# Causal attention in a decoder layer: the exponentials of a head as three operations, one per PSUM bank

## The chip, the cores and the metric

The kernel runs on one core of one Trainium2 chip. The core has five engines that run side by side and meet only at semaphores: TensorE (PE in the profile; PEld is its loading of weights), VectorE (DVE), ScalarE (ACT), GpSimd (POOL) and SyncE (SP), which issues DMAs. The metric is the device time of one execution in microseconds (us), as the median of several runs.

## The reference

One decoder layer over x of 4 x 512 x 512: causal self-attention with a low-rank key and value path, cross-attention to a context with a top-54 selection, and a mixture of eight experts, each followed by a layer norm. The change touches the self-attention alone:

```python
q = (x @ Wq).reshape(B, S, HEADS, HEAD_DIM).transpose(0, 2, 1, 3)      # 4, 16 heads, 512, 32
c_kv = x @ Wkv_down
k = (c_kv @ Wk_up) ...;  v = (c_kv @ Wv_up) ...
# rotary turn of 24 of the 32 columns of q and k
scores = jnp.einsum('bhqd,bhkd->bhqk', qf, kf) * scale
scores = jnp.where(causal, -jnp.inf, scores)
weights = jax.nn.softmax(scores, axis=-1)
out = jnp.einsum('bhqk,bhkd->bhqd', weights, v)
```

## The kernel before

The program is three stages, one behind the other: self-attention (A), cross-attention (B) and experts (C). Each engine has its own instruction list, in an order written out by hand.

**Stage A** treats four batches. Every list of steps (A_PE, A_ACT, A_DVE, A_POOL, lines 86 to 109) holds the work of one batch `b` and, woven into it, the preparation of the next one (`nxt`: transposes of x, projections, rotary turn, first scores of heads 0 to 4). TensorE runs its list as a hardware loop over b = 0, 1, 2 and then once, without the preparation, for the last batch. ScalarE and VectorE write b = 0 out, loop over b = 1, 2 and write the last batch out.

A head is computed twice on TensorE. **First scores** (`bq`, `max`; lines 984 and 986) give rows of queries; VectorE takes the row maxima from them (`nmf`, L1547), which are transposed (`mT`, L994) and copied into the operand `qcT` (L1557), so that the **second scores** (`bk`, lines 1006 and 1008) come out with keys in the partitions and the maximum subtracted already. Of the causal half only four pieces are computed, for key tiles t = 0, 1, 2, 3 with 512, 384, 256 and 128 columns, each followed by a 128-column matmul that adds the mask. `OFF` (line 50) puts them into three PSUM banks: t=0 in the first, t=1 and t=3 together in the second, t=2 in half of the third, 1280 columns in all (`st_ps`). There is one such buffer for all heads.

ScalarE then computes the **exponentials** (`exp`, L1260) of all 1280 columns in one operation into `pf`, which has room for two heads. For 12 of the 16 heads (`HALVED`) ScalarE rounds them to f16 (`hi`, phi, a copy at L1211) and VectorE or GpSimd takes the remainder (`lo`, plo, L1561 or L782); TensorE multiplies both halves with the values (`pv`, L1025 to L1027). For heads 3, 7, 11 and 15 it multiplies pf in f32 (L1022). ScalarE copies the result out of its bank (`osb`, L1211), VectorE divides by the row sums (L1569, L1570).

**The ring around the change**: TensorE's `bk` of head i waits for `exp_done` of head i-1 before its first matmul and adds one to `st_ready` after its last; ScalarE's `exp` of head i waits for that one and for the buffer in pf (head i-2's values or low half), and adds one to `exp_done`. The counts start at FREE = 16, put there by GpSimd at the program's start, and other waiters use them too: the copies of q, k and maxima for the next batch (L1211, L1536, L1557) wait until heads of this batch are through, and SyncE waits for the last.

In the lists, `exp.9` of ScalarE stands ahead of `pv.7 k0.2 hi.9 exp.10 pv.8`, and TensorE has `pv.7 k0.2 bk.10 pv.8 q0.3 k0.3 bk.11`; k0.3 writes the bank that ScalarE's `pv.8` copy empties. Later TensorE has `pv.11 bk.14 pv.12 bqn.2 bk.15 pv.13`, and ScalarE `exp.13 pv.11 hi.13 exp.14 pv.12 hi.14 exp.15`. Between `exp.14`'s and `hi.14`'s places in the last batch ScalarE also rounds a weight of stage B (`wqw`, line 1304), and VectorE takes its remainder ahead of `lo.14` (line 1631).

## Time and profile before

| what | us |
|---|---|
| three runs | 1641.68, 1644.14, 1635.61 (median 1641.68) |
| the profiled execution: span from its first to its last instruction (its time with what lies around the span is not given apart) | 1639.8 |
| TensorE busy | 1465.8 (89%) |
| VectorE busy | 1194.8 (73%) |
| ScalarE busy | 900.5 (55%) |
| GpSimd busy | 778.2 (47%) |
| stage A, from the first second scores to the last values | about 94 to 443 |

Busy time counts an engine's own operations. Idle time of an engine is put down to the operation that released it, so "[1.39 <-ACT pf L1260]" behind a TensorE row reads: it sat idle 1.39 us until ScalarE's exponential into pf was done. A record's time starts at its start and includes its way through the engine, so that records of one engine that follow each other closely overlap. The granted clock is a share of 2.4 GHz; it has the two levels 1.2 and 2.4 GHz, and a stretch shows their mean.

### The profile page before, as it was taken

Reading aid. Unit: us, or ns where it says so; the run is one execution under the profiler, and the core shown is the slowest. Engines: PE = TensorE matmul, PEld = TensorE weight load, DVE = VectorE, ACT = ScalarE, POOL = GpSimd, SP = SyncE. Lnnn points to the kernel's source line nnn. Section 1 sums busy time; section 2 is a strip of 40 time slices with the busy share of each in tenths; the row PEclk is TensorE's granted clock in tenths of the full one; section 3 lists DMA queues with packets and bytes.
Section 4 is the critical chain, followed back from the end, with each engine's and each line's share of the span. In section 5 each row is a group of like instructions: output and inputs, shape, how many; then the busy total and the mean of one; then the engine's idle time right before and its main releaser. Section 6 shows DMA issues by size and latency. Waiting matters only on the chain.

```text
span 1639.8 us, 27856 instructions
## 1 busy us (share of the span) xinstructions
PE 1465.8 (89%) x10404; PEld 898.9 (55%) x10404; DVE 1194.8 (73%) x2027; ACT 900.5 (55%) x1448; POOL 778.2 (47%) x693
## 2 busy tenths in 40 slices
PE   6699888897688889587999999999999999999984
PEld 2357666575544444243655665566556665666554
DVE  3777796978359999967776667666766676667657
ACT  3357676765544544554465556555655565556542
POOL 3745261821313314778464456445644564456422
PEclk9899898988589999878999999999999999999997
DMA  9500010003010210120001000100010001000002
GB/s 297 200 27 2 28 53 29 27 28 104 27 52 27 77 52 1 58 72 13 26 27 39 27 27 27 39 27 26 27 39 27 26 27 39 27 27 27 13 1 103
DMA packets 68148, 74.68 MB, mean 46 GB/s; under 512 B 9008, under 2 KB 46512, under 8 KB 66992
## 3 DMA queue, kind: packets, MB, share of 16 engines
q1 hardware_dynamic: 67440, 68.68, 12.9%
q10 hardware_dynamic: 576, 4.19, 0.7%
q8 instruction: 88, 1.44, 0.4%
q14 instruction: 44, 0.36, 0.1%
HBM read 49.66 MB, written 10.49 MB: 37 GB/s over the span
## 4 chain that ended last, share of the span: by engine, by line
PE 67%; DVE 14%; issue 9%; POOL 5%; ACT 4%; SPq 1%; DMA 0%; DVEq 0%; ACTq 0%; POOLq 0%
PE banks L1168 48%; PE banks L913 7%; PE banks L1006 2%; PE banks L1022 2%; PE banks L967 2%; PE banks L984 2%; DVE nmf L1547 2%; ACT pf L1260 1%; DVE wk L1667 1%; DVE top L1671 1%; PE banks L1008 1%; DVE cat L1529 1%; DVE attf L1678 1%; POOL mid L890 1%; POOL xsum L817 1%
## 5 line engine op out<-in xcount | busy, mean ns | idle before, releaser
L1168 PE MATMUL banks<-xc,w 128*128 128x512 f16 x2688 | 588.9, 381 | 15.6 <-ACT banks L1211 15.6
L1168 PEld LDWEIGHTS banks<-xc,w 128*128 128x128 f16 x2688 | 263.8, 98 | 335.3 <-ACT banks L1211 21.3
L1168 PE MATMUL banks<-wd,mid 128*128 128x256 f16 x2688 | 296.5, 273 | 4.7 <-ACT banks L1211 2.8
L1168 PEld LDWEIGHTS banks<-wd,mid 128*128 128x128 f16 x2688 | 262.8, 98 | 39.3 <-ACT banks L1211 3.1
L890 POOL TENSOR_TENSOR mid<-m,mid 128x512 f16<-128x512 f32 x64 | 74.6, 1165 | 315.5 <-ACT mid L1211 315.4
L1211 ACT ACTIVATE banks<-banks 128x512 f32<-128x512 f32 x192 | 108.3, 578 | 186.6 <-PE banks L1168 186.6
L890 POOL TENSOR_TENSOR mid<-msum,mid 128x512 f16<-128x512 f32 x128 | 186.1, 1472 | 0.0
L1492 DVE SCALAR_TENSOR_TENSOR w<-stage,w 128x512 f16<-128x512 f32 (+1 forms) x56 | 62.9, 1163 | 103.7 <-ACT w L1211 103.7
L1211 ACT ACTIVATE mid<-msum 128x512 f16<-128x512 f32 x128 | 81.1, 634 | 86.2 <-DVE msum L1854 30.1
L782 POOL TENSOR_TENSOR plo<-pf,phi 128x1280 f16<-128x1280 f32 x24 | 63.6, 2654 | 118.5 <-ACT phi L1211 118.4
L1547 DVE TENSOR_REDUCE nmf<-banks 128x1 f32<-128x512 f32 (+3 forms) x256 | 107.1, 480 | 10.2 <-PE banks L986 9.7
L1260 ACT ACTIVATE pf<-banks 128x1280 f32<-128x1280 f32 x64 | 79.1, 1236 | 42.1 <-PE banks L1008 25.1
L772 POOL TENSOR_TENSOR turn_a<-rows,cossin 128x384 f32<-128x384 f32 x32 | 36.6, 1144 | 116.2 <-ACT rows L1211 115.3
L1211 ACT ACTIVATE xc<-banks 128x512 f32<-128x512 f32 (+1 forms) x112 | 62.7, 598 | 49.5 <-PE banks L1115 28.4
L890 POOL TENSOR_TENSOR mid<-xc,mid 128x512 f16<-128x512 f32 x32 | 53.0, 1655 | 69.4 <-ACT mid L1211 69.4
L1006 PE MATMUL banks<-qcT,kcT 100*128 100x512 f16 (+3 forms) x256 | 69.6, 348 | 13.3 <-ACT pf L1260 11.8
L1492 DVE SCALAR_TENSOR_TENSOR wd<-stage,wd 128x512 f16<-128x512 f32 (+1 forms) x32 | 29.4, 960 | 65.9 <-ACT wd L1211 65.8
L1816 DVE TENSOR_TENSOR xc<-banks,xc 128x512 f32<-128x512 f32 x96 | 63.0, 681 | 17.2 <-ACT banks L1211 17.2
L1816 DVE TENSOR_TENSOR s<-banks,s 128x512 f32<-128x512 f32 x96 | 64.1, 683 | 14.4 <-PE banks L1168 14.4
L984 PE MATMUL banks<-kcT,qcT 96*128 96x512 f16 (+3 forms) x256 | 66.5, 332 | 8.1 <-DVE nmf L1547 6.8
L1211 ACT ACTIVATE s<-banks 128x512 f32<-128x512 f32 x96 | 56.2, 602 | 25.5 <-PE banks L1168 25.4
L1671 DVE MAX8 top<-wk 128x8 f32<-128x512 f32 x96 | 61.3, 680 | 0.0
(252 smaller groups left out, 2975.0 us busy)
## 6 DMA issues: line engine op xcount, KB each, us to landing
stage<-w_fold SPq DMA_DIRECT2D x24, 256.0 KB, 3.0
stage<-in_Wg SPq DMA_DIRECT2D x24, 256.0 KB, 3.2
stage<-in_Wu SPq DMA_DIRECT2D x24, 256.0 KB, 3.1
stage<-in_Wd SPq DMA_DIRECT2D x24, 256.0 KB, 2.8
vcat<-vnext SPq DMA_DIRECT2D x8, 528.0 KB, 3.5
x_in<-in_x SPq DMA_DIRECT2D x4, 1024.0 KB, 6.4
x_res<-in_x SPq DMA_DIRECT2D x4, 1024.0 KB, 6.3
c_raw<-in_ctx SPq DMA_DIRECT2D x4, 1024.0 KB, 5.5
```

The source lines that it names most:

```text
L782: nc.gpsimd.tensor_tensor(plo[:, i % 2, :], pf[:, i % 2, :], phi[:, i % 2, :], ALU.subtract).then_inc(p_lo_pool, 1)
L890: nc.gpsimd.tensor_tensor(mid16[:, v % 3, 1, blk], mid_value(name), mid16[:, v % 3, 0, blk], ALU.subtract)\
L913: mm = nc.tensor.matmul(out, l(x, i), r(y, i), start=(i == 0 and j == 0), stop=(i == n - 1 and j == 2))
L984: nc.tensor.matmul(score[:, o:o + w], qcT[0:K3, i, t * P:(t + 1) * P], kcT[0:K3, i, 0:w], start=True, stop=False)
L1006: nc.tensor.matmul(st_ps[:, o:o + w], kcT[0:K3 + G, i, t * P:(t + 1) * P], qcT[0:K3 + G, i, t * P:S], start=True, stop=False)
L1168: mm = nc.tensor.matmul(out, l(x, i), r(y, i), start=start and i == 0 and j == 0, stop=stop and i == k - 1 and j == 2, skip_group_check=True)
L1211: return nc.scalar.activation(out, in_, ACT.Copy, scale=scale)
L1260: nc.scalar.activation(pf[:, i % 2, :], st_ps[:, 0:TRI], ACT.Exp, scale=1.0 / (SQ * SQ * math.sqrt(HD))).then_inc(exp_done, 1)
L1492: return stt(out=out, in0=src, scalar=scale, in1=hi, op0=ALU.mult, op1=ALU.subtract)
L1547: nc.vector.tensor_reduce(nmf[:, t, i % G:i % G + 1], max_bank(b, i)[:, o:o + w], AX, ALU.max, negate=True)\
L1671: steps_of[j].step(nc.vector.max(top8[:, j, r + 1, :], srcs[j]))
L1816: tt_(saved, banks[:, k, :], saved, ALU.add).then_inc(c_sum, 1)
```

## The change

The exponentials become three operations, of columns 0 to 512, 512 to 1024 and 1024 to 1280: one per bank. ScalarE waits before each for its bank's scores and adds to `exp_done` after each; TensorE waits ahead of t=0, t=1 and t=2 for the piece of the head before that read that bank, and adds to `st_ready` after t=0, t=3 and t=2. For that t=3 moves ahead of t=2. All counts of the two semaphores are three times as large; waiters that meant a whole head wait for its third.

```diff
+ST_ORDER = (0, 1, 3, 2)
+ST_FIRST = (0, 1, 2)
+ST_LAST = (0, 3, 2)
+ST_COLS = ((0, 512), (512, 1024), (1024, TRI))
+SB = len(ST_COLS)
...
+            for s in (st_ready, exp_done):
+                pool.sem_inc(s, SB * FREE)
...
-                        pe.wait_ge(exp_done, own * H + (i + FREE))
-                        for t in range(TT):
+                        for t in ST_ORDER:
+                            if t in ST_FIRST:
+                                pe.wait_ge(exp_done, SB * (own * H + (i + FREE)) - SB + ST_FIRST.index(t) + 1)
...
-                        mm.then_inc(st_ready, 1)
+                            if t in ST_LAST:
+                                mm.then_inc(st_ready, 1)
...
-                        act.wait_ge(st_ready, g + (1 + FREE))
...
-                        nc.scalar.activation(pf[:, i % 2, :], st_ps[:, 0:TRI], ACT.Exp,
-                                             scale=1.0 / (SQ * SQ * math.sqrt(HD))).then_inc(exp_done, 1)
+                        for n, (lo, hi) in enumerate(ST_COLS):
+                            act.wait_ge(st_ready, SB * (g + FREE) + (n + 1))
+                            nc.scalar.activation(pf[:, i % 2, lo:hi], st_ps[:, lo:hi], ACT.Exp,
+                                                 scale=1.0 / (SQ * SQ * math.sqrt(HD))).then_inc(exp_done, 1)
...
-                        act.wait_ge(exp_done, g + (1 + FREE))
+                        act.wait_ge(exp_done, SB * (g + (1 + FREE)))
```

The remaining lines of the change multiply the other waits for `st_ready` and `exp_done` by SB. Lines behind the change carry higher numbers, so that 1006 becomes 1015, 1022 becomes 1032, 1211 becomes 1221 and 1260 becomes 1271.

TensorE in the last batch, from the values of head 11 (pf) over the second scores of head 14 to the values of head 12 (phi). Before:

```order
L1022 MATMUL banks<-vcat,pf 128x33 x9
L1006 MATMUL banks<-qcT,kcT 128x512 [waits exp_done]
L1008 MATMUL banks<-mask_kq,identb 128x128
L1006 MATMUL banks<-qcT,kcT 128x384
L1008 MATMUL banks<-mask_kq,identb 128x128
L1006 MATMUL banks<-qcT,kcT 128x256
L1008 MATMUL banks<-mask_kq,identb 128x128
L1006 MATMUL banks<-qcT,kcT 128x128
L1008 MATMUL banks<-mask_kq,identb 128x128
L1025 MATMUL banks<-vcat,phi 128x33 [waits p_lo_dve,a_pv_drained]
```

Here one wait ahead of t=0 stands for all three banks. The same place in the changed kernel, TensorE, last batch:

```order
L1032 MATMUL banks<-vcat,pf 128x33 x9
L1015 MATMUL banks<-qcT,kcT 128x512 [waits exp_done]
L1017 MATMUL banks<-mask_kq,identb 128x128
L1015 MATMUL banks<-qcT,kcT 128x384 [waits exp_done]
L1017 MATMUL banks<-mask_kq,identb 128x128
L1015 MATMUL banks<-qcT,kcT 128x128
L1017 MATMUL banks<-mask_kq,identb 128x128
L1015 MATMUL banks<-qcT,kcT 128x256 [waits exp_done]
L1017 MATMUL banks<-mask_kq,identb 128x128
L1035 MATMUL banks<-vcat,phi 128x33 [waits p_lo_dve,a_pv_drained]
```

Waits stand ahead of t=0, t=1 (384 columns) and t=2 (256), and t=3 (128) has moved ahead of t=2; what comes before and behind is unchanged.

ScalarE in the loop, from head 9's exponentials to its phi (REGISTER_ALU and ISA rows set registers for the counts). Before:

```order
L1254 REGISTER_ALU
L1260 ACTIVATE pf<-banks 128x1280 [waits a_pv_ready,st_ready]
L1211 ACTIVATE osb<-banks 128x132 [waits a_pv_ready]
L1211 ACTIVATE kcT<-banks 96x8x128 [waits a_k0_ready]
L1211 ACTIVATE phi<-pf 128x1280 [waits a_pv_ready,exp_done]
L1254 REGISTER_ALU
```

Head 9's exponential is one operation ahead of the osb copy of head 7. The same place in the changed kernel, ScalarE, loop:

```order
L1270 REGISTER_ALU [waits a_pv_ready]
L1271 ACTIVATE pf<-banks 128x512 [waits st_ready]
L1270 REGISTER_ALU
L1271 ACTIVATE pf<-banks 128x512 [waits st_ready]
L1270 REGISTER_ALU
L1271 ACTIVATE pf<-banks 128x256 [waits st_ready]
L1221 ACTIVATE osb<-banks 128x132 [waits a_pv_ready]
L1221 ACTIVATE kcT<-banks 96x8x128 [waits a_k0_ready]
L1275 ISA
L1221 ACTIVATE phi<-pf 128x1280 [waits a_pv_ready,exp_done]
```

Three operations with a wait each, and a register instruction ahead of each wait, stand ahead of the same osb, kcT and phi; one ISA instruction for phi's count is new.

## Rows read from the trace of the kernel before

**Rows 1.** The page's chain that ended last, shares of the span by line.

```profile
PE banks L1168 48%; PE banks L913 7%; PE banks L1006 2%; PE banks L1022 2%; PE banks L967 2%; PE banks L984 2%; DVE nmf L1547 2%; ACT pf L1260 1%; DVE wk L1667 1%; DVE top L1671 1%; PE banks L1008 1%; DVE cat L1529 1%; DVE attf L1678 1%; POOL mid L890 1%; POOL xsum L817 1%
```

**Rows 2.** Stretches: length, busy us of PE, PEld, DVE, ACT, POOL; clock, DMA, GB/s.

```profile
278.50:371.00 92.50, 82.67 (x991) 60.15 (x989) 77.06 (x141) 69.13 (x88) 43.70 (x39) 0.94 0.07 25
404.00:443.00 39.00, 29.98 (x346) 25.23 (x344) 13.73 (x20) 20.58 (x26) 8.12 (x11) 0.59 0.08 28
```

**Rows 3.** Line 1260: what its engine idled for, who waited for it.

```profile
  PE banks L1008: 25.1, 27
...
  PE banks L1006: 11.8, 12
```

**Rows 4.** ScalarE's groups by shape: count, busy us, mean ns, idle time before.

```profile
L1260 ACT ACTIVATE pf<-banks 128x1280 f32<-128x1280 f32 x64 | 79.1, 1236 | 42.1 <-PE banks L1008 25.1 <-PE banks L1022 17.0
...
L1211 ACT ACTIVATE rows<-banks 128x512 f32<-128x512 f32 x32 | 19.1, 596 | 28.3 <-PE banks L913 28.0
...
L1211 ACT ACTIVATE mid<-banks 128x256 f32<-128x256 f32 x1 | 0.4, 383 | 0.2 <-PE banks L1140 0.2
```

**Rows 5.** TensorE's groups: matmuls of the second (L1006) and first scores (L984).

```profile
L1006 PE MATMUL banks<-qcT,kcT 100*128 100x512 f16 (+3 forms) x256 | 69.6, 348 | 13.3 <-ACT pf L1260 11.8 <-DVE qcT L1557 1.5
...
L984 PE MATMUL banks<-kcT,qcT 96*128 96x512 f16 (+3 forms) x256 | 66.5, 332 | 8.1 <-DVE nmf L1547 6.8 <-issue 1.2
```

**Rows 6.** ScalarE in order of time, second loop pass: start, us, operation, idle before.

```profile
244.76 1.24 ACT L1260 ACTIVATE pf<-banks 128x1280 f32<-128x1280 f32 x1 [1.16 <-PE banks L1022]
...
249.23 0.29 ACT L1211 ACTIVATE osb<-banks 128x132 f32<-128x132 f32 x1
```

**Rows 7.** TensorE in order of time, second loop pass.

```profile
249.57 0.65 PE L967 MATMUL banks<-ident,cat 128*96 128x128 f16 x8 [1.35 <-ACT osb L1211]
...
260.10 0.39 PE L1006 MATMUL banks<-qcT,kcT 100*128 100x512 f16 x1 [1.39 <-ACT pf L1260]
...
264.53 0.18 PE L1025 MATMUL banks<-vcat,phi 128*128 128x33 f16 x1
```

**Rows 8.** GpSimd in order of time, second loop pass: head 13's low half.

```profile
261.45 2.61 POOL L782 TENSOR_TENSOR plo<-pf,phi 128x1280 f16<-128x1280 f32 x1 [7.96 <-ACT phi L1211]
```

**Rows 9.** ScalarE in order of time, last batch: heads 9, 10, 13, 14, wqw.

```profile
410.25 1.24 ACT L1260 ACTIVATE pf<-banks 128x1280 f32<-128x1280 f32 x1 [2.77 <-PE banks L1022]
411.38 0.28 ACT L1211 ACTIVATE osb<-banks 128x132 f32<-128x132 f32 x1
411.54 1.27 ACT L1211 ACTIVATE phi<-pf 128x1280 f16<-128x1280 f32 x1
413.25 1.24 ACT L1260 ACTIVATE pf<-banks 128x1280 f32<-128x1280 f32 x1 [0.44 <-PE banks L1008]
...
426.96 1.24 ACT L1260 ACTIVATE pf<-banks 128x1280 f32<-128x1280 f32 x1 [4.71 <-PE banks L1022]
...
429.97 1.24 ACT L1260 ACTIVATE pf<-banks 128x1280 f32<-128x1280 f32 x1 [0.44 <-PE banks L1008]
...
431.26 1.91 ACT L1211 ACTIVATE wqw<-x1row 128x2048 f16<-128x2048 f32 x1
```

**Rows 10.** TensorE in order of time, last batch: scores of heads 9 to 13, head 14's values.

```profile
406.20 0.39 PE L1006 MATMUL banks<-qcT,kcT 100*128 100x512 f16 x1 [0.58 <-ACT pf L1260]
...
411.54 0.61 PE L1006 MATMUL banks<-qcT,kcT 100*128 100x512 f16 x1 [1.39 <-ACT pf L1260]
...
417.97 0.61 PE L1006 MATMUL banks<-qcT,kcT 100*128 100x512 f16 x1 [0.48 <-DVE qcT L1557]
...
420.98 0.61 PE L1006 MATMUL banks<-qcT,kcT 100*128 100x512 f16 x1 [0.48 <-ACT pf L1260]
...
437.04 0.19 PE L1025 MATMUL banks<-vcat,phi 128*128 128x33 f16 x1 [3.26 <-DVE plo L1561]
```

**Rows 11.** TensorE's f32 values (L1022), from 422.4 to 443 and from 404 to 411.

```profile
L1022 PE MATMUL banks<-vcat,pf 128*128 128x33 f32 x40 | 8.9, 402 | 0.4 <-ACT osb L1211 0.4
...
L1022 PE MATMUL banks<-vcat,pf 128*128 128x33 f32 x20 | 2.4, 276 | 0.0
```

More of the change, by code:

```diff
@@ L688, in _ @@
             load_x(x_res, B - 1, res_loaded)
-            sp.wait_ge(st_ready, B * H + FREE)
+            sp.wait_ge(st_ready, SB * (B * H + FREE))
             sp.wait_ge(bw_lo, 1)
@@ L731, in _ @@
         def _(pool):
-            for s in [max_done, st_ready, exp_done, p_lo_pool, p_lo_dve, roped, cat_lo, nm_ready, v_moved[0], v_moved[1], comb_done, res_read,
+            for s in (st_ready, exp_done):
+                pool.sem_inc(s, SB * FREE)
+            for s in [max_done, p_lo_pool, p_lo_dve, roped, cat_lo, nm_ready, v_moved[0], v_moved[1], comb_done, res_read,
                       att_ready, x2_kept] + \
@@ L1013, in heads @@
                         if i not in HALVED:
-                            pe.wait_ge(exp_done, own * H + (i + 1 + FREE))
+                            pe.wait_ge(exp_done, SB * (own * H + (i + 1 + FREE)))
                         if i % 8 == 0:
@@ L1066, in _ @@
             pe.wait_ge(max_done, B * H * 4 + FREE)
-            pe.wait_ge(exp_done, B * H + FREE)
+            pe.wait_ge(exp_done, SB * (B * H + FREE))
             for k in ("q1", "k1", "mT", "pv"):
@@ L1243, in heads @@
                         if i == 0:
-                            act.wait_ge(st_ready, (own - 1) * H + (8 * half + 8 + FREE))
+                            act.wait_ge(st_ready, SB * ((own - 1) * H + (8 * half + 8 + FREE)))
                         scaled(kcT[0:K3, half * 8:half * 8 + 8, i * P:(i + 1) * P],
@@ L1533, in heads @@
                         if i == 0:
-                            dve.wait_ge(st_ready, (own - 1) * H + (8 * half + 8 + FREE))
+                            dve.wait_ge(st_ready, SB * ((own - 1) * H + (8 * half + 8 + FREE)))
                         nc.vector.tensor_copy(qcT[0:K3, half * 8:half * 8 + 8, i * P:(i + 1) * P],
@@ L1554, in heads @@
                         dve.wait_ge(a_ready["mT"], a_upto(own, u))
-                        dve.wait_ge(st_ready, (own - 1) * H + (i * G + G + FREE))
+                        dve.wait_ge(st_ready, SB * ((own - 1) * H + (i * G + G + FREE)))
                         src = a_bank(u).bitcast(F16)[K3:K3 + G, 0:S]
```

## The prediction

> **What bounds the kernel now.** I read the chain of work that ended last first, for who sets the end. Its shares by line [rows 1] show TensorE's products of the third stage at 48% of the span; the exponentials (L1260) have 1%, the second scores (L1006, L1008) 3% together. The change works in the first stage alone, about 94 to 443 us, so I next read that stage in stretches [rows 2]. In the third loop pass (278.5 to 371 us) TensorE is busy 82.67 of 92.50 us at a granted clock of 0.94, VectorE 77.06 and ScalarE 69.13: TensorE runs nearly without a break. In the last batch, which has no following batch to fill its gaps (404 to 443 us), ScalarE works 20.58 and VectorE 13.73 of 39.00 us, and TensorE's 29.98 us come at a mean clock of 0.59. So there the handovers between TensorE and ScalarE should show, and in the loop hardly. Third, the waits of the exponentials [rows 3]: ScalarE sat idle 25.1 us (27 times) until the last matmul of the second scores (L1008), and TensorE 11.8 us (12 times) until an exponential. 11.8 us is the first bound on the gain: 0.7% of the span, if every wait vanished and nothing else came late.
>
> **The three operations against one.** One exponential of 1280 columns takes 1236 ns; a PSUM read of 512 columns takes 596 ns and one of 256 takes 383 [rows 4]. By those rows the three pieces last 0.60 + 0.60 + 0.38 = 1.58 us as recorded, 0.34 more than now. But ScalarE's records overlap: the exponential at 410.25 lasts 1.24 and the next operation starts 1.13 later, and the osb copy at 411.38 lasts 0.28 and its follower starts 0.16 later [rows 9]. With 0.11 of overlap the pieces start at 0, 0.49 and 0.98 and end at 0.60, 1.08 and 1.36: the whole ends 0.12 later, and so does whatever follows on ScalarE. Per head that is 0.12 (lower bound, taken, because the overlapping rows are waiting instructions of the same engine) to 0.34 us (upper bound, no overlap between pieces); over 64 heads 7.7 to 21.8 us of ScalarE's time, most of it beside TensorE's work.
>
> The Trainium skill, "ScalarE: Activation LUTs", section "What ACT_TABLE_LOAD costs", speaks against splitting: 186 ns for each ACTIVATE beside 0.833 ns an element, about 93 ns of it overlapped. The trace's 1236, 596 and 383 ns agree within 20 ns; by the page's overlap a head would cost 2 x 93 = 0.19 us instead of 0.12, and the forecast below would come out about 0.7 us later.
>
> The waits added on TensorE (three in a head's second scores instead of one, with a register instruction or two in the loop) I cost at nothing: the first scores already have three such waits among the same matmuls, and their mean is 332 ns against 348 [rows 5]. If the cover of queued matmuls fails, it is issue time of the size of a register instruction, 16 times a batch; nothing in the trace shows one. A piece that waits for its bank holds osb and phi behind it on ScalarE, but never longer than the whole exponential held them, which waited for the last bank. The larger counts in the waits of VectorE, SyncE and the copies are the same moments as before, at no cost.
>
> **What the handover by bank gives.** An exponential now ends and the next scores start 0.05 later: 410.25 + 1.24 = 411.49, and 411.54 [rows 9, 10]. After the change the first pair of matmuls (t=0) can start at 0.60 + 0.05 = 0.65 after the exponential's start, t=1 and t=3 at 1.13, t=2 at 1.41, instead of all at 1.29. How long the eight matmuls keep TensorE depends on its clock: the 512-column matmul takes 0.39 at 260.10 and 0.61 at 411.54 [rows 7, 10]; the 0.22 between is 512 columns at 1.2 against 2.4 GHz. 1792 columns make 0.75 us at the high and 1.49 at the low level, 0.53, 0.43, 0.21 and 0.32 of it for t=0, 1, 3, 2. So where TensorE has waited all along, it leaves the scores at 1.41 + 0.16 = 1.57 instead of 2.04 (high, gain 0.47, and 0.5 with rounding of the pitch) or at 0.65 + 1.49 = 2.14 instead of 2.78 (low, gain 0.64). Where it waited less, the gain is at most its wait.
>
> **The loop passes.** Two exponentials of each pass stand in TensorE's way. (a) Head 9's (244.76) follows the weighted values of head 7; behind it on ScalarE stand osb, a kcT copy, phi, head 10's exponential and the osb copy of head 8 (249.23), and TensorE waits 1.35 us for that copy at 249.57 [rows 6, 7]. The scores of head 10, between, will be earlier by some 0.5 us, and TensorE will only wait longer at this place: the limit is ScalarE's queue, which gets longer by 2 x 0.12 = 0.24. So here each pass **loses 0.24**. (b) Head 13's exponential follows the values of head 11, and TensorE waits 1.39 before the scores of head 14 (260.10). Here it gains about 0.5, but head 13's low half on GpSimd (261.45, 2.61 us, ending at 264.06) has to be there when TensorE comes to head 13's values at 264.53 [rows 7, 8]; it ends 0.12 later, at 264.18, so of the gain 0.30 is left. The first pass has the low clock and more room there (gain 0.63), the third 0.26. Sum of three passes: (0.63 + 0.30 + 0.26) - 3 x 0.24 = **0.5 us**, within nothing.
>
> **The last batch.** The same two steps recur, and the queue between them is thin, so I follow it row by row [rows 9, 10].
> 1. Head 9's scores wait 0.58 at 406.20 for head 8's exponential; it starts earlier (at the first bank's scores) and is handed over by bank: gain 0.58.
> 2. Head 9's exponential starts at 410.25 - 0.58 = 409.67. Head 10's scores start at 410.32 and end at 411.81 instead of 411.54 + 1.49 = 413.03: gain 1.2.
> 3. Head 10's exponential now starts at 413.25, right behind those scores. After the change ScalarE is what holds it: 409.67 + 1.25 + 0.16 (osb) + 1.16 (phi) = 412.24. Head 11's scores follow at 412.89 and, at the low clock, end at 414.38 instead of about 416.0: gain 1.6.
> 4. Head 12's scores wait for a VectorE copy (417.97) whose source follows head 11's scores: 1.6 is handed on.
> 5. Head 13's wait of 0.48 (420.98) goes as well: gain 2.1. Head 11's values follow.
> 6. Head 13's exponential moves from 426.96 to 424.86; ScalarE then does osb and phi, and head 14's starts at 424.86 + 2.57 = 427.43 instead of 429.97: 2.5. The weight copy wqw behind it (431.26) comes 2.5 - 0.12 = 2.4 earlier, and with it VectorE's low halves, for which head 14's values now wait 3.26 (437.04).
> The stage thus ends 2.4 us earlier. From it goes 0.12 for one exponential (head 1) in ScalarE's queue at the batch's start. Sum: 2.4 - 0.1 + 0.5 = **2.8 us**.
>
> The profiled span is 1639.8 us and the median of the three runs 1641.68 (1635.61 to 1644.14), so the span lies 1.9 under it and inside the runs. The stages behind take the gain over as a shift: 1639.8 becomes 1637.0, and the median 1641.7 - 2.8 = **1638.9 us**, 0.17%. A measurement of this kernel can tell about 0.5%, 8.2 us, from no change.
>
> **The rivals.**
> *ScalarE eats the gain.* The pieces do not overlap, because each starts with a wait of its own. Then each costs 0.34 instead of 0.12: in (a) 0.68 a pass, in (b) GpSimd ends 0.34 later and about 0.22 of each gain goes, and in the last batch four exponentials in the queue give back 4 x 0.22 = 0.9. 2.8 - 3 x 0.66 - 0.9 - 0.2 = -0.3: 1642 us. For it: every piece waits. Against it: the operations in [rows 9] wait too and overlap.
> *TensorE's clock stays up.* In 404 to 443 us the granted clock is 0.59 [rows 2]; the values of an f32 head (L1022) take 402 ns a record from 422.4 to 443 and 276 ns from 404 to 411 [rows 11], and the scores 1.49 instead of 0.75 us. What the engine did in this stretch was 33-column matmuls with waits of up to 1.39 us between them. With shorter waits it may keep the high level: two f32 heads at about 2.05 us each (8.9 busy for two against 2.4 for one) and the scores of heads 12, 13 and 14 at 0.74 make 4.1 + 2.2 = 6.3 us, and falls avoided in the passes some 1.5 more (an estimate: two scores' worth): 1638.9 - 7.8 = 1631 us. For it: the waits shrink in the stretch where the clock is lowest. Against it: the wait of 3.26 (437.04) and part of the others remain.
> *Slower: ScalarE becomes the bound of the loop.* Price 0.34 us (a little more with the register instructions before each wait) for every head that has it on the path; with all 64 it is 21.8 us, 1663 us. It passes 0.5% from 25 heads on (25 x 0.34 = 8.5) if no gain stands against it. ScalarE is busy 69.13 of 92.50 us and would become 69.13 + 16 x 0.34 = 74.6 [rows 2]; with 18 us still free it is not the bound by load, only by order, and (a) is the one place in a pass where I found that. With 40 heads on the path: 1655 us.
>
> **How the numbers follow.** Forecast (1636 to 1641) 0.5; ScalarE eats the gain 0.2; clock stays up 0.2; slower 0.08; the rest 0.02 is that the waits fall in the same order as now and nothing changes. The likeliest time is 1638.9. Low end: the clock rival, 1631. High end: 1642 of the first rival, and one more low stretch of the clock of about 7 us, half of which is lost: 1645.5. Faster by over 0.5% (under 1633.5) is the clock rival, 0.2; slower by over 0.5% (over 1649.9) the third, 0.08; within 0.5% the rest, 0.72. Outside the range lie the third rival and the lower half of the second, 0.18.
>
> **What would show it.** Right: the pieces at about 0.59, 0.59 and 0.38 us with starts 0.49 apart where the scores are ready; TensorE's waits for the exponentials down from 11.8 to under 6 us; the wait at (a) for head 8's osb longer, not shorter; each loop pass within 0.5 us of now; the last batch 2 to 3 us shorter. Wrong: starts 0.6 apart (no overlap); passes shorter by over 1 us each (then TensorE, not ScalarE's queue, set (a)); the last batch at a clock well over 0.59; or ScalarE rows without a gap through a pass, and passes longer by 2 us or more.

## The result, and the profile after

| measurement | changed kernel, median us (runs) | kernel before, median us (runs) | ratio, 95% interval |
|---|---|---|---|
| first | 1632.42, 1624.99 to 1640.53 (20) | 1639.11, 1631.15 to 1647.45 (20) | 0.9958, 0.994 to 0.9976 |
| again, in the study | 1637.44, 1627.69 to 1647.19 (12) | 1636.80, 1631.19 to 1647.48 (23) | 0.9993, 0.9963 to 1.0023 |
| a third time | 1633.23, 1627.00 to 1642.71 (12) | 1640.15, 1631.41 to 1647.36 (23) | 0.9974, 0.9947 to 1.0002 |

The first measurement gives 6.7 us between the medians, 0.41%. Over all runs of the study (44 of the changed kernel, 132 of the kernel before) the means are 1634.4 and 1639.7 us: 5.3 us less, with a 95% interval of 3.5 to 7.2 worked out from the scatter of the runs. Forecast were 2.8 us less and a range of 1631 to 1645.5; the time lies in the range and the direction is right, and the gain came out about twice as large. The 1632.42 us lie below the 1636 to 1641 of the forecast proper: the range held them because its low end was the price of a rival, TensorE's clock.

The pieces first. ScalarE's and TensorE's groups of the changed kernel, which answer to [rows 4] and [rows 5] (line, engine, operation, count, busy us, mean ns, idle time before):

```profile
L1271 ACT ACTIVATE pf<-banks 128x512 f32<-128x512 f32 x128 | 70.1, 600 | 23.3 <-PE banks L1032 14.3 <-PE banks L1017 7.2 <-POOL plo L790 1.4
...
L1015 PE MATMUL banks<-qcT,kcT 100*128 100x512 f16 (+3 forms) x256 | 68.6, 342 | 6.6 <-ACT pf L1271 5.3 <-DVE qcT L1568 1.0
L992 PE MATMUL banks<-kcT,qcT 96*128 96x512 f16 (+3 forms) x256 | 66.3, 332 | 5.4 <-DVE nmf L1558 4.1 <-DVE qcT L1547 1.2
```

The exponentials' line in the changed kernel, to be read beside [rows 3]: what ScalarE idled for, and (last line) what TensorE idled for it:

```profile
  PE banks L1032: 14.3, 8
  PE banks L1017: 8.3, 8
  POOL plo L790: 1.4, 3
...
  PE banks L1015: 5.3, 10
```

ScalarE's wait for the last matmul of the scores went from 25.1 to 8.3 us and TensorE's wait for an exponential from 11.8 to 5.3. A wait is new: ScalarE sits idle 1.4 us until GpSimd has finished a low half (plo).

Now the time by stage. Both kernels from the first to the last second scores of the three loop passes, then the last batch, and within it the stretch from head 15's first scores to the end of the stage (length, busy us of PE, PEld, DVE, ACT, POOL; granted clock, DMA share, GB/s). Before:

```profile
93.79:362.69 268.90, 240.56 (x2815) 175.23 (x2812) 207.11 (x373) 190.53 (x248) 129.65 (x114) 0.91 0.08 28
362.69:443.47 80.78, 61.05 (x734) 48.67 (x734) 50.53 (x92) 46.00 (x56) 15.98 (x14) 0.71 0.21 73
...
407.00:443.47 36.47, 27.56 (x303) 23.35 (x301) 11.84 (x15) 18.72 (x26) 8.12 (x11) 0.55 0.08 30
```

After:

```profile
90.80:359.05 268.25, 240.06 (x2814) 172.73 (x2813) 207.02 (x373) 195.73 (x343) 130.07 (x114) 0.93 0.09 28
359.05:433.06 74.01, 58.35 (x734) 45.55 (x734) 49.73 (x91) 47.69 (x88) 15.92 (x14) 0.78 0.23 80
...
401.62:433.06 31.44, 23.15 (x303) 18.99 (x301) 13.31 (x16) 19.67 (x40) 8.08 (x11) 0.73 0.09 35
```

The three passes together are 0.65 us shorter (0.5 was forecast), one by one 0.40 shorter, 2.17 shorter and 1.92 longer. The last batch is 6.8 us shorter, where 2.3 was forecast, and TensorE's work in it shrank by 2.7 us though it does the same matmuls: they ran at a higher mean clock, 0.73 instead of 0.55 in the last stretch. That stretch accounts for 5.0 of the 6.8 us; what lies ahead of it is taken up below. Stages B and C take 1197.4 us against 1196.3. The program's start, which the change doesn't touch, happened to be 3 us shorter in this execution; how much it varies is told below.

### The profile page after: what moved, and what is told of

It is laid out like the page before. It is cut to its first block, busy times and chain, and to the rows that moved or that the text cites. A ratio compares the mean times of both kernels' runs of the same rounds, so it can differ in the third digit from the quotient of the medians.

```text
span 1630.5 us, 28102 instructions
## 1 busy us (share of the span) xinstructions
PE 1466.4 (90%) x10404; PEld 893.2 (55%) x10404; DVE 1187.1 (73%) x2027; ACT 907.6 (56%) x1576; POOL 778.1 (48%) x693
## 4 chain that ended last, share of the span: by engine, by line
PE 66%; DVE 13%; issue 10%; POOL 6%; ACT 4%; SPq 1%; DMA 0%; DVEq 0%; ACTq 0%; POOLq 0%
PE banks L1178 49%; PE banks L921 7%; PE banks L1032 2%; DVE nmf L1558 2%; PE banks L1015 2%; PE banks L975 1%; PE banks L992 1%; DVE top L1682 1%; DVE wk L1678 1%; DVE attf L1689 1%; ACT pf L1271 1%; PE banks L1125 1%; POOL mid L898 1%; POOL xsum L825 1%; POOL xsum L822 1%
## 5 line engine op out<-in xcount | busy, mean ns | idle before, releaser
L1271 ACT ACTIVATE pf<-banks 128x512 f32<-128x512 f32 (+1 forms) x192 | 87.7, 533 | 23.3 <-PE banks L1032 14.3
L780 POOL TENSOR_TENSOR turn_a<-rows,cossin 128x384 f32<-128x384 f32 x32 | 37.2, 1162 | 111.0 <-ACT rows L1221 109.9
L1221 ACT ACTIVATE phi<-pf 128x1280 f16<-128x1280 f32 x48 | 61.5, 1281 | 1.9 <-PE banks L1037 1.8
```

What stands on the lines that cost most here:

```text
L780: nc.gpsimd.tensor_tensor(dst[:, :, :, :], pair, cs, ALU.mult).then_inc(roped, 1)
L1221: return nc.scalar.activation(out, in_, ACT.Copy, scale=scale)
L1271: nc.scalar.activation(pf[:, i % 2, lo:hi], st_ps[:, lo:hi], ACT.Exp, scale=1.0 / (SQ * SQ * math.sqrt(HD))).then_inc(exp_done, 1)
```

## The experiments

Between executions of one kernel the time varies by 16 us, so each experiment is read in two ways: by its runs, and by where its profiled execution spent the time. The second is this table, from the trace of each kernel: up to the first second scores, the three passes together, the last batch from its first second scores to stage B's first matmul (with its granted clock), and the rest.

| kernel | start | three passes | last batch (clock) | stages B, C |
|---|---|---|---|---|
| before | 93.8 | 268.9 | 80.8 (0.71) | 1196.3 |
| after | 90.8 | 268.3 | 74.0 (0.78) | 1197.4 |
| after_again | 98.8 | 268.6 | 71.7 (0.80) | 1196.2 |
| after_third | 93.9 | 264.8 | 72.0 (0.79) | 1194.6 |
| last_only | 95.5 | 270.5 | 71.9 (0.81) | 1197.1 |
| loop_only | 88.7 | 267.8 | 77.6 (0.75) | 1196.4 |
| no_handover | 88.6 | 269.4 | 79.7 (0.69) | 1196.1 |
| spare_before | 88.6 | 268.8 | 76.0 (0.86) | 1196.7 |
| to_pe_only | 92.1 | 264.9 | 72.6 (0.81) | 1197.4 |
| to_act_only | 95.5 | 272.1 | 75.5 (0.73) | 1196.2 |
| osb_first | 98.6 | 272.6 | 73.9 (0.78) | 1197.3 |
| spare_after | 93.9 | 264.9 | 76.7 (0.80) | 1196.8 |
| wqw_late | 93.9 | 267.4 | 70.5 (0.80) | 1196.5 |
| wqw_last | 88.7 | 267.8 | 75.9 (0.73) | 1197.2 |

### Which part of the program: last_only, loop_only

Three questions are made switches in the changed kernel: whether a batch's exponentials are in pieces, whether they start bank by bank, and whether TensorE takes the banks back one by one. `own` is the batch; the last one is number B - 1. last_only:

```diff
+def in_pieces(own):         return last_batch(own)
+def by_bank_to_act(own):    return last_batch(own)
+def by_bank_to_pe(own):     return last_batch(own)
...
-                            if t in ST_FIRST:
+                            if t in ST_FIRST and by_bank_to_pe(own):
                                 pe.wait_ge(exp_done, SB * (own * H + (i + FREE)) - SB + ST_FIRST.index(t) + 1)
+                            elif t == 0:
+                                pe.wait_ge(exp_done, SB * (own * H + (i + FREE)))
...
-                            if t in ST_LAST:
+                            if t in ST_LAST and by_bank_to_act(own):
                                 mm.then_inc(st_ready, 1)
+                        if not by_bank_to_act(own):
+                            mm.then_inc(st_ready, SB)
...
-                        for n, (lo, hi) in enumerate(ST_COLS):
-                            act.wait_ge(st_ready, SB * (g + FREE) + (n + 1))
+                        for n, (lo, hi) in enumerate(ST_COLS if in_pieces(own) else ((0, TRI),)):
+                            if by_bank_to_act(own):
+                                act.wait_ge(st_ready, SB * (g + FREE) + (n + 1))
+                            elif n == 0:
+                                act.wait_ge(st_ready, SB * (g + (FREE + 1)))
```

> The three operations and the handover by bank in the last batch alone; in the loop passes one operation per head, handed over whole. Tail theory (the gain lies in the last batch: about 2.4 us by the handover itself and 3 to 4 us more because TensorE's granted clock stays higher there): 5 to 6 us under the kernel before, ratio about 0.9965, and the stretch from head 7's scores to the stage's end 5 to 7 us shorter than the 45.2 us of before. Loop theory (every loop pass gains 1.5 to 2 us and the last batch only its 2): about 2 us under, ratio 0.9988.

loop_only:

```diff
+def in_pieces(own):         return not last_batch(own)
+def by_bank_to_act(own):    return not last_batch(own)
+def by_bank_to_pe(own):     return not last_batch(own)
```

> The complement: by bank in batches 0 to 2, whole in the last batch. Tail theory: 0.5 to 1.5 us under the kernel before, ratio 0.999 to 1.000; the last batch as long as before. Loop theory: 4 to 6 us under, ratio about 0.997, each pass 1.5 to 2 us shorter than 92.3 us.

last_only took 1634.12 us (1624.01 to 1638.58), ratio 0.9954 (0.9929 to 0.9978); loop_only 1642.96 (1632.19 to 1649.40), ratio 0.9999 (0.9972 to 1.0026). The change in the last batch alone has the whole gain; the change in the 48 heads of the loop has none that the runs can tell (the interval is 4.4 us to either side). The stretch from head 15's first scores to the stage's end, in last_only:

```profile
406.37:437.82 31.45, 22.97 (x302) 18.77 (x301) 13.51 (x16) 19.68 (x40) 8.08 (x11) 0.73 0.09 34
```

and in loop_only:

```profile
397.44:434.14 36.70, 27.57 (x303) 23.36 (x301) 11.84 (x15) 18.69 (x26) 8.12 (x11) 0.56 0.08 30
```

The first is the changed kernel's (31.44 at 0.73), the second that of before (36.47 at 0.55).

### The pieces without the handover: no_handover

```diff
+def in_pieces(own):         return True
+def by_bank_to_act(own):    return False
+def by_bank_to_pe(own):     return False
```

> Three operations per head, but the first waits for the whole scores and TensorE waits for the whole exponential: the bare price of splitting. If it is 0.12 us per head as the record overlap says: pieces start 0.49 apart, and on the paths found (two heads a pass, four to six in the last batch, with their handovers) 1 to 2 us over the kernel before, ratio 1.0005 to 1.0015. If the price were 0.34: 4 to 5 us over, ratio 1.003.

1644.49 us (1635.98 to 1648.36), ratio 1.0016 (0.9992 to 1.0040): the three operations by themselves, with t=3 already ahead of t=2, cost 2.6 us or nothing (the interval reaches from 1.3 us less to 6.6 us more), and they don't lift the clock:

```profile
400.58:437.73 37.15, 27.57 (x302) 23.35 (x301) 11.84 (x15) 19.49 (x40) 8.13 (x11) 0.56 0.08 29
```

### The clock without the handover: spare_before

The kernel before, with spare matmuls of 512 columns in the last batch ahead of the second scores of heads 10, 11, 13, 14 and 15, where TensorE waits anyway. Their products are not used; the exponential is still one operation handed over whole.

```diff
+SPARE = {10: 4, 11: 2, 13: 2, 14: 4, 15: 2}
...
+                        if last_batch(own) and i in SPARE:
+                            if i == min(SPARE):
+                                pe.wait_ge(max_done, B * H * 4 + FREE)
+                            for _ in range(SPARE[i]):
+                                nc.tensor.matmul(banks[:, 0, :], ident16[:, :], wq[:, 0, 0, :], start=True, stop=True)
```

> The kernel before, with spare matmuls of 512 columns (result unused, into a bank that is free there) in TensorE's waits of the last batch: 4 ahead of the scores of heads 10 and 14, 2 ahead of those of heads 11, 13 and 15, 14 in all, 3.0 us at the high clock inside 5.1 us of waits. Nothing else changes. If what the last batch gains beyond 2.4 us is the clock: granted clock well over 0.59 in that stretch and 2 to 4 us under the kernel before, ratio 0.998. If the clock has other reasons, or does not set the length there: 0 to 2 us over, ratio 1.000 to 1.001.

1632.34 us (1624.72 to 1643.14), ratio 0.9968 (0.9940 to 0.9995): faster than the kernel before by useless work. (In the trace before, the waits ahead of these five heads add up to 4.2 us, not 5.1.)

```profile
401.78:433.48 31.70, 23.94 (x318) 18.91 (x315) 12.89 (x15) 18.40 (x26) 8.08 (x11) 0.89 0.09 34
```

The stretch is 4.8 us shorter than before at a clock of 0.89, and within 0.3 us of the changed kernel's at 0.73. So a higher clock alone, without the handover, can shorten this stretch by as much as the change does. That does not make the change's gain all clock. From head 9's second scores to head 14's, in before, spare_before and the changed kernel:

```profile
406.20:428.25 22.05, 17.83 (x182) 14.83 (x182) 7.05 (x10) 11.78 (x15) 5.24 (x2) 0.61 0.01 2
400.98:418.81 17.83, 15.25 (x195) 11.36 (x195) 8.10 (x10) 11.56 (x15) 5.20 (x2) 1.00 0.00 1
400.83:417.51 16.68, 13.90 (x189) 11.21 (x184) 9.27 (x14) 11.81 (x25) 5.19 (x2) 0.90 0.01 2
```

With the exponential handed over whole, the high level throughout makes 17.83 us of 22.05; the changed kernel needs 16.68 at a clock of 0.90. The clock is worth some 4.2 us here, and the shorter waits about 1.2 us beyond it.

### Which direction of the handover: to_pe_only, to_act_only

to_pe_only:

```diff
+def in_pieces(own):         return True
+def by_bank_to_act(own):    return False
+def by_bank_to_pe(own):     return True
```

> The three exponentials wait for the whole of a head's scores, as one did before; only TensorE takes the banks back one by one. Theory (the time comes from TensorE's shorter waits, which also keep its clock up): TensorE still starts the next scores at 0.65 us after the first exponential's start, so its wait before the scores of heads 10 and 14 is 0.69 instead of 1.39 us and the last batch runs at a granted clock over 0.70: about 1635 us, ratio 0.996 to 0.998. The other theory (ScalarE's earlier start makes the gain): no gain, 1640 to 1642 us, last batch at about 0.6.

to_act_only:

```diff
+def in_pieces(own):         return True
+def by_bank_to_act(own):    return True
+def by_bank_to_pe(own):     return False
```

> Each exponential starts with its bank's scores, but TensorE waits for all three of a head before the next scores. Theory (TensorE's waits are what counts): the wait before the scores of heads 10 and 14 is 1.39 + 0.12 = 1.5 us as the pieces last longer, except where the exponential itself waited for the scores (heads 11 and 15, where it starts 0.5 to 1.0 earlier); the last batch stays at a granted clock of about 0.6: 1639 to 1642 us, ratio 0.999 to 1.001. The other theory: 1635 us.

to_pe_only took 1631.63 us (1628.50 to 1639.81, 8 runs), ratio 0.9948 (0.9923 to 0.9974); to_act_only 1640.57 (1633.01 to 1644.04), ratio 1.0001 (0.9977 to 1.0025). TensorE ahead of the scores of head 10 and the last stretch, in to_pe_only (the scores have line 1034 here, the exponentials 1295):

```profile
401.91 0.39 PE L1034 MATMUL banks<-qcT,kcT 100*128 100x512 f16 x1 [0.69 <-ACT pf L1295]
```

```profile
398.07:429.52 31.45, 23.15 (x302) 18.97 (x301) 13.06 (x16) 19.81 (x40) 8.08 (x11) 0.73 0.09 34
```

and in to_act_only:

```profile
414.71 0.61 PE L1034 MATMUL banks<-qcT,kcT 100*128 100x512 f16 x1 [1.46 <-ACT pf L1295]
```

```profile
410.10:443.03 32.93, 25.10 (x303) 20.93 (x301) 12.14 (x16) 19.78 (x40) 8.12 (x11) 0.61 0.09 33
```

Giving the banks back to TensorE is enough for the gain: 0.69 instead of 1.39 us of waiting, and the same 31.45 us as the whole change. By its runs the other direction gives nothing. Its profiled last stretch is nonetheless 3.5 us shorter than before at a clock of 0.61, while its passes are 3.2 us longer; one profile doesn't say whether that is the mean of its executions, and this stays open. In that profile the waits before the scores of heads 11 and 13 are gone (0.48 us each before), and head 11's values ran at the high level, as in the changed kernel.

### ScalarE's queue in the passes: osb_first

```diff
-    ... exp.9 pv.7 k0.2 hi.9 exp.10 pv.8 hi.10 k0.3 exp.11 pv.9
+    ... exp.9 pv.7 k0.2 hi.9 pv.8 exp.10 hi.10 k0.3 exp.11 pv.9
```

> The changed kernel, and in the three loop passes ScalarE copies the values of head 8 (osb) ahead of head 10's exponentials instead of behind them; the last batch is as in the changed kernel. If ScalarE's queue at that copy is what lets the loop passes gain nothing (the prediction's step a): TensorE's wait before the copied bank goes from 1.0 to 1.9 us to under 0.4, head 11's scores wait up to 0.3 more, and each pass is 0.8 to 1.2 us shorter: 3 us under the changed kernel at the same clock, 1629 to 1631 us, ratio 0.994. If another queue holds the pass (GpSimd's low half of head 13, or VectorE): the wait only moves, and the time is the changed kernel's, 1632 us within 1.

1633.93 us (1628.09 to 1644.28), ratio 0.9957 (0.9932 to 0.9982): the changed kernel's time. TensorE's waits at this place in its first pass:

```profile
156.03 0.39 PE L1015 MATMUL banks<-qcT,kcT 100*128 100x512 f16 x1 [0.23 <-ACT pf L1271]
159.18 0.65 PE L975 MATMUL banks<-ident,cat 128*96 128x128 f16 x8 [0.65 <-ACT osb L1221]
162.64 0.21 PE L1035 MATMUL banks<-vcat,phi 128*128 128x33 f16 x1 [1.58 <-ACT kcT L1221]
```

ScalarE over the same stretch (a row is a group of like operations that follow each other; its time is that of the group):

```profile
155.38 1.36 ACT L1271 ACTIVATE pf<-banks 128x512 f32<-128x512 f32 x3 [1.10 <-PE banks L1032]
156.61 0.30 ACT L1221 ACTIVATE osb<-banks 128x132 f32<-128x132 f32 x1
156.77 1.04 ACT L1221 ACTIVATE kcT<-banks 96x1024 f16<-96x1024 f16 x1
157.67 1.29 ACT L1221 ACTIVATE phi<-pf 128x1280 f16<-128x1280 f32 x1
158.83 0.30 ACT L1221 ACTIVATE osb<-banks 128x132 f32<-128x132 f32 x1
158.99 1.38 ACT L1271 ACTIVATE pf<-banks 128x512 f32<-128x512 f32 x3
160.41 1.27 ACT L1221 ACTIVATE phi<-pf 128x1280 f16<-128x1280 f32 x1
161.59 1.00 ACT L1221 ACTIVATE kcT<-banks 96x1024 f16<-96x1024 f16 x1
```

From 155.38 on no row but the first has idle time. The copy of head 8 is earlier, its wait fell from 1.90 to 0.65, and the next operation of ScalarE's queue, the copy of kcT, is waited for 1.58 instead of 0.15 us. From head 10's scores to the values after kcT it is 6.61 us, against 6.47 in the changed kernel. So it is ScalarE's whole work between heads 9 and 11 that TensorE waits for here, not its order. The 0.8 to 1.2 us a pass that the first theory promised did not come; this execution's passes (272.6 us) are the longest of all.

### The wait that remains: spare_after, wqw_late, wqw_last

The changed kernel waits 3.24 us in the last batch until VectorE has the low half of head 14, whose phi stands behind the rounding of stage B's weight wqw on ScalarE. spare_after fills waits with spare matmuls as above:

```diff
+SPARE = {10: 2, 14: 2, 15: 2}
+SPARE_PV = {14: 12}
...
+                            for _ in range(SPARE_PV.get(i, 0)):
+                                nc.tensor.matmul(banks[:, 0, :], ident16[:, :], wq[:, 0, 0, :], start=True, stop=True)
                         wait_low(pe, own, i)
```

> The changed kernel with 2 spare 512-column matmuls ahead of the scores of heads 10, 14 and 15 and 12 ahead of the values of head 14 in the last batch; their products are not used. If the clock's part of the gain is one and the same thing with the change and with spare matmuls: nothing more up to head 14, so 1630 to 1632 us, of which 1 to 2 us come from head 14's wait on, where the f32 values of head 15 take 2.4 instead of 4.5 us. If the two add up: about 5 us under the changed kernel, 1627 us.

1634.65 us (1628.74 to 1646.89), ratio 0.9965 (0.9940 to 0.9991), and the stretch is the longest of the changed ones:

```profile
399.42:435.45 36.03, 30.30 (x320) 21.39 (x319) 13.79 (x16) 19.67 (x40) 8.08 (x11) 0.71 0.08 30
```

```profile
426.00 1.46 PE L1036 MATMUL banks<-wq,ident 128*128 128x512 f16 x3 [2.11 <-ACT osb L1236]
```

Neither expectation came as a whole. The twelve spare matmuls stood behind another wait, that for the bank which ScalarE empties; they began at 426.00 after 2.11 us without work, took 5.3 us for 12 at the low level, and held up head 14's values. From head 14's scores to the stage's end it is 17.33 us, against 15.55 in the changed kernel, although head 15's f32 values then took 2.4 instead of 4.5 us, as the first expectation has it. The larger loss lies ahead of the twelve: from head 9's scores to head 14's it is 19.49 us, against 16.68, with head 11's values at the low level (4.42 us instead of 2.37). So this run does not show whether the two gains add up. Spare work paid in spare_before, where it was done before the awaited operation was; the twelve here were not.

wqw_late puts wqw behind head 14's phi, and VectorE's part of it behind the low half:

```diff
-            at = last.index(("hi", 14))
+            at = last.index(("hi", 14)) + 1
...
-            heads(last[:at], B - 1, None)
+            heads(last[:at + 1], B - 1, None)
...
-            heads(last[at:], B - 1, None)
+            heads(last[at + 1:], B - 1, None)
```

> The changed kernel, in the last batch with the rounding of wqw on ScalarE behind head 14's phi instead of ahead of it, and its remainder on VectorE behind head 14's low half. If the wait of 3.24 us before head 14's values is on the path: phi and low half come 1.8 and 2.9 us earlier, the wait shrinks to under 0.8, and the time is 2 to 3 us under the changed kernel, 1630 us; it may be more, since the f32 values of head 15 no longer follow a long wait (4.5 against 2.4 us). If stage B's first transposes wait for something else (the wait of 4.46 us for GpSimd's cxT), the time is the changed kernel's within 1 us.

1636.40 us (1624.72 to 1640.31), ratio 0.9979 (0.9949 to 1.0008), beside after_again's 0.9993. The wait before head 14's values is 2.12 us instead of 3.24, now for ScalarE's copy of head 13's values, which had slipped behind wqw; the stretch is 30.74 us, 0.7 shorter than in the changed kernel. The medians of the two lie 1.0 us apart and their means 3.4; with 12 runs each, that is told neither from nothing nor from the 2 to 3 us expected.

wqw_last puts it one step further, behind that copy too:

```diff
-            at = last.index(("hi", 14))
+            at = last.index(("pv", 14))
```

> The changed kernel with the rounding of wqw in the last batch behind ScalarE's copy of head 13's values, just ahead of that of head 14's, and its remainder on VectorE behind head 14's low half. If ScalarE's queue is what head 14's values wait for: the wait, 3.24 us in the changed kernel, goes under 1 us, the f32 values of head 15 take 2.4 instead of 4.5 us, and the stretch from head 15's first scores to the stage's end is 27 to 29 us instead of 31.4; 1628 to 1632 us. If something else is next (VectorE's low half, GpSimd): the stretch stays at 30.5 or more.

1635.66 us (1627.18 to 1641.01), ratio 0.9974 (0.9948 to 1.0000), beside after_third's 0.9974: nothing gained. The wait of 3.24 us did go, to 0.47, but in the profiled execution TensorE ran the stretch at almost the low level throughout (the f32 values of heads 11 and 15 took 4.42 and 4.48 us), and what was saved in waiting was spent in slower matmuls:

```profile
400.20:432.33 32.13, 27.27 (x302) 22.42 (x301) 12.70 (x15) 19.69 (x40) 8.08 (x11) 0.57 0.06 23
```

### The changed kernel again: after_again, after_third

Unchanged kernels, beside wqw_late and wqw_last.

> The changed kernel once more, beside the next one: 1632 to 1634 us at a mean granted clock of 0.943 to 0.945, and 1636 to 1637 us where its runs are brought to a clock of 0.940.

> The changed kernel a third time. Theory: from the first second scores to the end of the program it takes 1536 to 1540 us against 1542 to 1546 with an exponential that is handed over whole, and what differs between measurements of one kernel is how long the program needs up to its first second scores (88.6 to 98.8 us in the profiles so far, whatever the kernel): 1632 to 1637 us, ratio 0.996 within 0.0025, the profiled last batch at 71 to 75 us from head 0's second scores. If the first measurement was luck: 0.999 to 1.000, and a last batch of 78 us or more.

The times are in the first table: 1637.44 and 1633.23 us. The first missed what was expected by 3 to 5 us, at a mean granted clock of 0.941 where 0.943 to 0.945 was expected (brought to 0.940 with the slope told at the end, its mean is 1639.1, where 1636 to 1637 was expected). Its profiled last stretch does not show why:

```profile
407.26:439.17 31.91, 24.18 (x302) 19.67 (x301) 13.08 (x16) 19.69 (x40) 8.08 (x11) 0.70 0.09 34
```

The third has it at 31.57 us and 0.69. Of the changed kernel's three profiled last batches (74.0, 71.7, 72.0 us) none comes near 77.6 to 80.8 of the three kernels whose last batch hands an exponential over whole and has no spare work (before, loop_only, no_handover). The means differ by 6.8 us, those of the stretch from head 15's first scores by 5.1 (31.4 to 31.9 against 36.5 to 37.2 us). The runs give 5.3 (3.5 to 7.2), with which the stretch agrees best. after_third took 1531.4 us from its first second scores to the end, less than the 1536 to 1540 expected: its three passes are 3.5 to 3.9 us shorter than in the two other executions of the same kernel. What after_again had against it in its profiled execution is the start, 98.8 us, the longest of all; whether its other runs had that too, the runs don't show.

## Why the prediction was right, and where it was too small

**The three operations** cost what the lower bound said. The pieces take 0.60, 0.60 and 0.40 us, and three of them and the follower in the changed kernel's last batch read:

```profile
404.81 1.36 ACT L1271 ACTIVATE pf<-banks 128x512 f32<-128x512 f32 x3 [2.29 <-PE banks L1032]
406.04 0.30 ACT L1221 ACTIVATE osb<-banks 128x132 f32<-128x132 f32 x1
```

The follower starts 1.23 us after the first piece, against 1.13 before [rows 9]: 0.10 a head. Pieces that each begin with a wait do overlap here, and the rival in which they don't is out. ScalarE's busy time rose from 900.5 to 907.6 us, 7.1 for 64 heads (7.7 forecast). By the fixed 186 ns an operation that the Trainium skill, "ScalarE: Activation LUTs", section "What ACT_TABLE_LOAD costs", gives, about 93 of them overlapped by the next operation, an estimate for the two further pieces is 0.19 us a head; the trace shows 0.10, and that decides.

**TensorE's added waits** cost nothing that shows: the second scores' matmuls have a mean of 342 ns, against 348 [rows 5]. The clock is in these means too. In the second pass, where head 13's eight matmuls run at the high level without a wait in both kernels, they take 0.79 us from their start to that of the next matmul (250.81 to 251.60), against 0.80 before (255.54 to 256.34).

**Step (a) of the passes** held. In the changed kernel the scores of head 10 come earlier and TensorE waits the longer for the copy of head 8, in the first pass

```profile
152.29 0.65 PE L975 MATMUL banks<-ident,cat 128*96 128x128 f16 x8 [1.90 <-ACT osb L1221]
```

and in the second 1.90 as well, where it was 1.35 [rows 7]. From head 9's second scores to head 11's the second and third pass are each 0.26 us longer, where 0.24 was forecast; the first is 0.21 shorter. osb_first shows that the reason is the work in ScalarE's queue, as said; a better order would not have saved it. **Step (b)** came as forecast where it can be followed: the wait before head 14's scores fell from 1.39 to 0.69, 0.77 and 0.77 us. In the second pass 0.27 us of that is left at head 13's values (8.19 us from the first of head 11's values before, 7.92 after), where 0.30 was forecast. They begin there at 259.52, 0.05 after GpSimd's low half of head 13 ends (256.85 + 2.62 = 259.47), and without a wait. For whole passes the sign set up beforehand, each within 0.5 us of now, did not come: the second is 2.17 us shorter and the third 1.92 longer (at a clock of 0.90 against 0.93). That the sum, 0.65, is near the 0.5 is luck, as the three passes took 268.3, 268.6 and 264.8 us in three executions of the changed kernel. loop_only's 0.9999 agrees with a gain near nothing, but can't tell a few tenths either.

**The last batch** is the term that was mis-sized: 2.4 us forecast, 6.5 in the trace from head 13's first scores on, of which about 5 are the change's. TensorE at the places of the prediction's steps in the changed kernel:

```profile
405.46 0.39 PE L1015 MATMUL banks<-qcT,kcT 100*128 100x512 f16 x1 [0.69 <-ACT pf L1271]
408.04 0.61 PE L1015 MATMUL banks<-qcT,kcT 100*128 100x512 f16 x1 [0.23 <-ACT pf L1271]
410.34 0.18 PE L1035 MATMUL banks<-vcat,phi 128*128 128x33 f16 x1 [0.42 <-POOL plo L790]
412.91 0.18 PE L1035 MATMUL banks<-vcat,phi 128*128 128x33 f16 x1 [0.71 <-POOL plo L790]
417.51 0.39 PE L1015 MATMUL banks<-qcT,kcT 100*128 100x512 f16 x1 [0.69 <-ACT pf L1271]
...
426.64 0.19 PE L1035 MATMUL banks<-vcat,phi 128*128 128x33 f16 x1 [3.24 <-DVE plo L1572]
```

They answer to 411.54 and 437.04 in [rows 10] and to these rows of before, the first of which is head 13's first scores:

```profile
398.28 0.61 PE L984 MATMUL banks<-kcT,qcT 96*128 96x512 f16 x1 [3.83 <-DVE nmf L1547]
...
414.55 0.61 PE L1006 MATMUL banks<-qcT,kcT 100*128 100x512 f16 x1 [0.48 <-ACT pf L1260]
...
428.25 0.61 PE L1006 MATMUL banks<-qcT,kcT 100*128 100x512 f16 x1 [1.39 <-ACT pf L1260]
```

Counted from head 13's first scores (398.28 before, 394.39 after, 3.89 apart already), the gain was:

| up to | forecast | measured |
|---|---|---|
| head 9's scores | 0.58 | 1.48 |
| head 10's scores | 1.2 | 2.19 |
| head 11's scores | 1.6 | 2.62 |
| head 13's scores | 2.1 | 3.43 |
| head 14's scores | 2.5 | 6.85 |
| head 14's values, the stage's end | 2.4 | 6.5 |

Up to head 13 the waits fell as the steps said. The surplus of 0.9 to 1.3 us was there from the first row on, and that row's 0.9 is not shown to be the change's. Before, head 13's first scores follow a wait of 3.83 us for VectorE's maxima, and the 7.92 us up to head 9's second scores run at a mean clock of 0.63; after, the 6.44 us there run at 1.00. That wait comes and goes without the change: spare_before has it (3.83), and so has wqw_last (3.52), which hands over by bank; loop_only and no_handover, which hand over whole in the last batch, don't. From head 9's second scores to the stage's end it is 37.27, 37.50 and 37.94 us in before, loop_only and no_handover, and 32.23, 32.69 and 32.35 in the three profiles of the changed kernel: 5.1 us in the mean (5.0 in the two kernels compared here), where the forecast has 1.8, its 2.4 less the 0.58 of step 1.

Then comes the leap at head 11's values in f32, 20 matmuls of 33 columns and the first two that follow, by window before

```profile
422.45:426.86 4.41, 4.41 (x22) 4.28 (x20) 1.33 (x1) 0.00 (x0) 0.00 (x0) 0.50 0.00 0
```

and after:

```profile
414.46:416.82 2.36, 2.36 (x22) 2.25 (x20) 1.31 (x1) 1.02 (x1) 0.00 (x0) 1.00 0.00 0
```

2.05 us less without a wait in it: the same work at 2.4 instead of 1.2 GHz. Head 13's scores ahead of it take 0.80 instead of 1.47 us up to the first of these values, and the wait behind it is 0.69 instead of 1.39. So about 2.05 + 0.7 = 2.75 of the 5.0 us are the clock, and the rest, 2.3, is the forecast's 1.8 with a few tenths more.

The step that failed is the one that took the clock as given ("at the low clock, end at 414.38"). The prediction had the clock rising as a rival of its own (0.2) and priced it at 7.8 us with two f32 heads. About a third of that came, the 2.75: head 11's values rose to the high level; head 15's, behind the 3.24 us that remained, did not (4.48 us before, 4.47 after). The prediction had also named a last batch at a clock well over 0.59 as a sign that it was wrong, and from head 9's scores on the clock went from 0.56 to 0.74. Forecast and rival should have been one sum, with the clock's part as a term between 0 and 7.8, since in these traces what shortens TensorE's waits mostly changes what its clock does as well. In all 14 profiles head 11's values take either 4.42 or 2.37 us: 4.42 in the three that hand the last batch's exponentials over whole and have no spare work, 2.37 in seven of the nine in which TensorE gets its banks back one by one (not in spare_after and wqw_last), and 2.37 in spare_before and to_act_only. The clock of the last stretch says the same: it is 0.55 to 0.56 in the three profiles with long waits and nothing in them, 0.89 with spare work in the waits, 0.69 to 0.73 where TensorE gets its banks one by one. wqw_last (0.57, with the short waits) shows that it isn't certain in any one execution. What decides it in one execution the runs don't show.

**What came late next** is GpSimd. In the changed kernel it makes the low halves of heads 9 and 10 in one piece:

```profile
407.57 5.19 POOL L790 TENSOR_TENSOR plo<-pf,phi 128x1280 f16<-128x1280 f32 x2 [11.09 <-ACT phi L1221]
```

Before, they lay 3 us apart with a gap. TensorE now waits 0.42 and 0.71 us for them, above, and ScalarE 1.4. In spare_before, at a clock of 0.89, it waits 0.48 and 0.70 us for low halves of GpSimd, and 3.23 us for that of head 14. That these waits are what keeps its stretch from going below 31.4 us is argued, not shown: no run took work from GpSimd.

**The slower rival** (ScalarE as the bound of the loop) did not come: the three passes together are no longer than before. Nothing here beats the changed kernel beyond the intervals. to_pe_only has the lowest ratio, 0.9948 (0.9923 to 0.9974), and does with two waits fewer a head on ScalarE; wqw_late has the shortest last batch, 70.5 us, and a ratio of 0.9979 (0.9949 to 1.0008).

## What to carry to other kernels

Where two engines pass one buffer to and fro, hand it back bank by bank first; here, as far as the runs can tell, the direction back to TensorE alone gave the gain, and only in the batch that has no other work to fill TensorE's waits. When a wait of TensorE goes in a stretch where its granted clock is low, put the clock into the sum as a term from nothing up to the whole low-level surcharge of the work behind the wait. And before believing half a per cent, see from the trace how much a part that the change doesn't touch varies from one execution to the next.

## What the runs showed that was not expected

- The part of the program before the first second scores took 88.6 to 98.8 us in the 14 profiled executions, with nothing changed in it: more than the effect studied. Longest and shortest in a row each, after_again

```profile
0.00:98.80 98.80, 66.97 (x312) 34.02 (x313) 57.12 (x83) 33.27 (x51) 43.93 (x53) 0.83 0.64 206
```

and no_handover

```profile
0.00:88.62 88.62, 59.98 (x313) 30.19 (x314) 50.84 (x83) 33.27 (x51) 44.00 (x53) 0.92 0.71 230
```

  TensorE and VectorE are 6 to 7 us busier for the same number of operations, and TensorE's clock is lower. What sets this off was not tried. The three passes vary by as much, from 264.8 to 272.6 us.
- Over the 272 executions whose clock is listed, each kernel taken about its own mean, the time falls by 1.1 us for every 0.001 of mean granted clock, with a correlation of -0.90. Most of what looks like scatter goes with TensorE's clock.
- Useless matmuls in TensorE's waits made the kernel before faster: 1632.34 against 1641.10 us, ratio 0.9968 (0.9940 to 0.9995).
